# The second attention: loops over query head groups instead of key heads

### Which function is being tuned?

```python
q = (x @ Wq + bq)      # 112 x 512
k = (ctx @ Wk + bk)    # 375 x 128
v = (ctx @ Wv + bv)    # 375 x 128
q = q.reshape(b, l, KVH, GROUPS, HD).transpose(0, 2, 3, 1, 4)   # KVH 8, GROUPS 4, HD 16
k = k.reshape(b, s, KVH, HD).transpose(0, 2, 1, 3)
v = v.reshape(b, s, KVH, HD).transpose(0, 2, 1, 3)
scores = jnp.einsum('bkgld,bksd->bkgls', q, k) / sqrt(HD) + mask[:, :, None]
attn = jax.nn.softmax(scores, axis=-1)
out = jnp.einsum('bkgls,bksd->bkgld', attn, v).transpose(0, 3, 1, 2, 4).reshape(b, l, H)
x = out @ Wo + bo + x
return (x - mu) / jnp.sqrt(var + EPS) * gamma + beta
```

### What does the change do?

The loop runs over 8 units, (query group j, half a of the key heads), j outermost. One unit still has 4 scores of 112x375, 4 exponentials and 3 turned tiles. The group's sums, value products, scaling, splitting and its share of the output projection stand inside the loop; the last group's stand behind it. The queries of a group are written four times side by side (q_four: the first group by VectorE, the others by GpSimd), turned by 4 transposes, and parted in low and high rows by one ScalarE and one VectorE instruction. The selecting matrix, its load and its products are gone. GpSimd widens the sums. The scores have 2 banks instead of 3. The second half of the output is stored from ScalarE's queue.

The diff, mostly its added lines; the removed ones stand in the kernel above:

```diff
--- before.py
+++ after.py
+LAST = len(UNITS) - 1
...
+PT_TILES = 9
...
+PT_ACT = [(u, t) for u in range(len(UNITS)) for t in range(NT) if t == 0 or t == 2 and u % 4 == 3]
+PT_DVE = [(u, t) for u in range(len(UNITS)) for t in range(NT) if (u, t) not in PT_ACT]
...
+        pT1 = [raw_flat[:, RAW_FREE + i * J * S:RAW_FREE + (i + 1) * J * S] for i in range(PT_TILES)]
+        q_low = pT_s[:, :, :, :].rearrange("p s l t -> p (s l t)")[:, 0:2 * PAIRS * S].rearrange("p (i n) -> p i n", i=2)
+        qr_ps = (proj[(NUMBER["Q1", 0, 0] + 2) % 3], y_ps, o_ps, y_ps)
+        o1_ps = (t_ps, o_ps)
+        q_four = (ctx_raw[0:S, 0:D], ctx_raw[0:S, D:2 * D], hn[:, :], ctx_raw[0:S, 0:D])
+        z_four = q_row
+        z_ps = (t_ps, o_ps, t_ps, s_ps[1])
+        y1_ps = (s_ps[0], s_ps[1])
...
-            sp.dma_start(pick_raw, pick_d).then_inc(pick_loaded, 16)
-            for half in range(2):
-                cols = slice(half * D // 2, (half + 1) * D // 2)
-                sp.wait_ge(fin, half + 2)
-                sp.dma_start(out_d[:, cols], x_sb[:, cols]).then_inc(out_stored, 16)
+            sp.wait_ge(fin, 2)
+            sp.dma_start(out_d[:, 0:D // 2], x_sb[:, 0:D // 2]).then_inc(out_stored, 16)
...
+            for j in range(1, J):
+                pool.wait_ge(proj_out, NUMBER["Q1", 0, 0] + j // 2 + 1)
+                if j == J - 1:
+                    pool.wait_ge(qr_mm, 1)
+                pool.wait_ge(four, j)
+                pool.tensor_copy(q_four[j].rearrange("s (k r d) -> s k r d", k=KV, r=4),
+                                 q_sb[:, j * P:(j + 1) * P].rearrange("s (k d) -> s k d", k=KV).unsqueeze(2).broadcast_to([S, KV, 4, HS])
+                                 ).then_inc(four, 1)
+
...
+                                 zsum1[:, j, :].unsqueeze(2).broadcast_to([S, KV, HS])).then_inc(z_wide, 1)
...
-            def pick_matrix(w):
-                if w == 0:
-                    act.wait_ge(pick_loaded, 16)
-                    act.activation(pick[:, :], pick_raw, ACT.Copy).then_inc(pick_out, 1)
...
+            def queries1_low(j):
+                act.wait_ge(qr_mm, j + 1)
+                after(act, qh_dve, j - 1)
+                act.activation(q_low[:, j % 2, :], qr_ps[j][:, 0:PAIRS * S], ACT.Identity, scale=par[:, P_LOWQ:P_LOWQ + 1]
+                               ).then_inc(q_part, 1)
+
+            def exps1(u, cs):
+                j, a = UNITS[u]
+                for c in cs:
+                    act.wait_ge(max1_done, PAIRS * u + c + 1)
+                    i = unit_probs(u, c)
                     act.activation(p_sb[:, i, 0:T], p_sb[:, i, 0:T], ACT.Exp, bias=nmax1[:, i:i + 1], scale=-1.0,
+                                   accum_out=zsum1[:, j, 2 * c + a:2 * c + a + 1]).then_inc(exp1, 1)
+
+            def probs1_out(u, t):
+                if (u, t) in PT_ACT:
+                    n = NT * u + t
+                    act.wait_ge(t1_mm, n + 1)
+                    after(act, pv1_mm, n - PT_TILES + 1)
+                    act.activation(pT1[n % PT_TILES], proj[t][:, 0:PAIRS * S], ACT.Copy).then_inc(pt1_act, 1)
+
+            def sums1_out(j):
+                act.wait_ge(z_mm, j + 1)
+                act.activation(z_sb[:, j, :], z_ps[j][:, S:2 * S], ACT.Copy).then_inc(z_out, 1)
+
+            def heads1_hi(j):
+                act.wait_ge(o_norm, j + 1)
+                act.activation(oT_s[:, 0, j, :], wide[:, j, :], ACT.Identity, bias=par[:, P_BV1:P_BV1 + 1]).then_inc(o_hi, 1)
+
+            queries1_low(0)
+            exps1(0, range(0, 2))
+            queries1_low(1)
+            exps1(0, range(2, 4))
 
...
+            for u, (j, a) in enumerate(UNITS):
+                if a and j:
+                    sums1_out(j - 1)
+                if u < LAST:
+                    exps1(u + 1, range(0, 1))
+                if a and j:
+                    heads1_hi(j - 1)
+                probs1_out(u, 0)
+                if u < LAST:
+                    exps1(u + 1, range(1, 3))
+                probs1_out(u, 1)
+                probs1_out(u, 2)
+                if u in (0, 2):
+                    queries1_low(u // 2 + 2)
+                if u < LAST:
+                    exps1(u + 1, range(3, 4))
+            sums1_out(J - 1)
+            heads1_hi(J - 1)
+            act.wait_ge(fin, 3)
+            act.dma_start(out_d[:, D // 2:D], x_sb[:, D // 2:D]).then_inc(out_stored, 16)
...
+            def queries1_turn(j):
+
+                pe.wait_ge(four, j + 1)
+                if j == 2:
+                    pe.wait_ge(v1_out, NT)
+                if j == 3:
+                    pe.wait_ge(qh_dve, 2)
+                for c in range(PAIRS):
+                    mm = pe.transpose(qr_ps[j][:, c * S:(c + 1) * S], q_four[j][:, c * P:(c + 1) * P], ident[0:S, 0:S])
+                mm.then_inc(qr_mm, 1)
+
+            def scores1(u, c):
+                j, a = UNITS[u]
+                n = PAIRS * u + c
+                if a + c == 0:
+                    pe.wait_ge(qh_dve, j + 1)
                 if n == 0:
                     pe.wait_ge(proj_out, NUMBER["K1", 0, PAIRS - 1] + 1)
                     pe.wait_ge(pads, 7)
                 if n == 1:
                     pe.wait_ge(v1_out, 1)
+                after(pe, max1_done, n - 1)
+                pe.matmul(s_ps[n % 2][0:S, 0:T1], qh_all[:, j, c, :], kh_all[:, c, a, :],
                           start=True, stop=True).then_inc(s1_mm, 1)
 
...
+            def probs1_turn(u, t):
                 if t == 0:
+                    pe.wait_ge(exp1, PAIRS * (u + 1))
+                if u:
+                    wait_probs(pe, u - 1, t)
+                for c in range(PAIRS):
+                    mm = pe.transpose(proj[t][:, c * S:(c + 1) * S], p_sb[:, unit_probs(u, c), t * P:(t + 1) * P],
                                       ident[0:S, 0:S])
                 mm.then_inc(t1_mm, 1)
 
+            def heads1_out(u, t):
+                j, a = UNITS[u]
+                if u + t == 0:
                     pe.wait_ge(v1_out, NT)
+                if a + t == 0:
+                    if j == 1:
+                        pe.wait_ge(qh_dve, 3)
+                    after(pe, o_norm, j - 1)
+                wait_probs(pe, u, t)
                 rows = P if t < NT - 1 else T - (NT - 1) * P
                 for c in range(PAIRS):
+                    mm = pe.matmul(o1_ps[j % 2][2 * HS * c:2 * HS * (c + 1), 0:S], v_wide[0:rows, t, 2 * c + a, :],
+                                   pT1[(NT * u + t) % PT_TILES][0:rows, c * S:(c + 1) * S],
+                                   start=(a + t == 0), stop=(a == 1 and t == NT - 1))
                 mm.then_inc(pv1_mm, 1)
+
+            def sums1_turn(j):
+
+                pe.wait_ge(z_wide, j + 1)
+                if j == J - 1:
+                    pe.wait_ge(max1_done, PAIRS * len(UNITS))
+                pe.transpose(z_ps[j][:, S:2 * S], z_four[:, j * P:(j + 1) * P], ident[0:S, 0:S]).then_inc(z_mm, 1)
+
+            def out1(j):
+                if j == 0:
+                    pe.wait_ge(qh_dve, J)
+                for l, r in ((0, 0), (0, 1), (1, 0)):
+                    if r == 0:
+                        pe.wait_ge(o_lo if l else o_hi, 2 * GROUPS + j + 1)
+                    else:
+                        wait_low(pe, ("LO", 0), j)
+                    mm = pe.matmul(y_ps[0:S, :], oT_s[:, l, j, :], weights(("LO", 0), r)[:, j, :],
+                                   start=(j + l + r == 0), stop=(j == J - 2 and l == 1))
+                if j == J - 2:
+                    mm.then_inc(y_mm, 1)
+
+            def out1_last(j):
+
+                pe.wait_ge(max1_done, PAIRS * len(UNITS))
+                for l, r, half in ((0, 0, 0), (0, 1, 0), (0, 0, 1), (0, 1, 1), (1, 0, 0), (1, 0, 1)):
+                    if l + r + half == 0:
+                        pe.wait_ge(o_hi, 2 * GROUPS + j + 1)
+                        wait_low(pe, ("LO", 0), j)
+                    elif l and half == 0:
+                        pe.wait_ge(o_lo, 2 * GROUPS + j + 1)
+                    cols = slice(half * D // 2, (half + 1) * D // 2)
+                    mm = pe.matmul(y1_ps[half][0:S, 0:D // 2], oT_s[:, l, j, :], weights(("LO", 0), r)[:, j, cols],
+                                   start=(l + r == 0), stop=(l == 1))
+                    if l:
+                        mm.then_inc(y_mm, 1)
 
             turn_x(0)
             values1(1, range(0, 2))
             turn_x(1)
             values1(1, range(2, 4))
             queries1(0)
+            queries1(1, range(0, 2))
             queries1_turn(0)
+            queries1(1, range(2, 4))
+            scores1(0, 0)
+            scores1(0, 1)
             values1(2, range(0, 2))
             queries1_turn(1)
+            scores1(0, 2)
             values1(2, range(2, 4))
             scores1(0, 3)
+            for c in range(PAIRS):
+                scores1(1, c)
+            for u, (j, a) in enumerate(UNITS):
+                for i in range(PAIRS):
+                    if i < NT:
```

(166 more changed lines are left out.)

254 lines of the change are left out of this document (27 added, 227 removed).

### What does the profiler show before the change?

One profiled execution on the slowest core, in us unless ns is written; L12 is line 12 of the kernel. 1 busy time (PEld: TensorE's weight loads), 2 busy tenths in 40 slices (PEclk: granted clock), 3 DMA queues, 4 the chain that ended last, 5 costly groups with the idle time before them and its releaser, 6 DMA issues.

```text
span 336.9 us, 5267 instructions; the slowest of 8 cores (329.3 to 336.9 us)
## 1 busy us (share of the span) xinstructions
PE 307.7 (91%) x1784; PEld 265.4 (79%) x1784; DVE 248.8 (74%) x523; ACT 210.6 (63%) x487; POOL 135.8 (40%) x148
## 2 busy tenths in 40 slices
PE   2748999999999999999999999999988999998972
PEld 2636898899889989978988998998887788976552
DVE  2587578786686887796886685868888699289944
ACT  3481567757476866565686574677658758379940
POOL 0355157286046416024351760761427820870001
PEclk9977999999999999999999999999999799999998
DMA  6994761743635383330734634345543288300000
GB/s 147 317 267 132 271 236 24 262 136 130 230 96 190 125 273 120 137 118 24 261 126 152 227 147 157 125 135 201 192 139 123 114 262 308 113 0 0 2 0 28
DMA packets 9849, 50.92 MB, mean 151 GB/s; under 512 B 1336, under 2 KB 2312, under 8 KB 4336
## 3 DMA queue, kind: packets, MB, share of 16 engines
q1 hardware_dynamic: 9568, 50.57, 45.0%
q0 software_dynamic: 256, 0.03, 0.1%
HBM read 50.33 MB, written 0.23 MB: 150 GB/s over the span
## 4 chain that ended last, share of the span: by engine, by line
PE 64%; issue 10%; DVE 8%; DMA 6%; POOL 5%; ACT 3%; SPq 2%; POOLq 0%; DVEq 0%; ACTq 0%
PE bank L790 55%; DMA w_raw<-in_w 6%; PE bank L866 4%; PE bank L848 3%; POOL w_split L392 3%; DVE w_split L1256 3%; DVE hb_s L1256 2%; PE bank L868 2%; POOL w_split L451 1%; DVE p_all L1284 1%; ACT w_split L467 1%; SPq L304 1%; PE bank L831 1%; DVE v_s L1256 1%; POOL w_split L447 1%
## 5 line engine op out<-in xcount | busy, mean ns | idle before, releaser
L392 POOL TENSOR_TENSOR w_split<-w_raw,w_split 128x512 fp32r<-128x512 f32 x72 | 93.1, 1320 | 54.8 <-ACT w_split L467 52.4
L467 ACT ACTIVATE w_split<-w_raw 128x512 fp32r<-128x512 f32 x168 | 93.1, 626 | 15.9 <-DMA w_raw<-in_w 13.6
L790 PE MATMUL bank<-ctx_s,w_split 128*128 128x376 f32 x396 | 77.5, 342 | 3.7 <-DVE kT_s L1266 3.1
L790 PEld LDWEIGHTS bank<-ctx_s,w_split 128*128 128x128 f32 x396 | 68.3, 191 | 4.9 <-DVE kT_s L1266 3.3
L1256 DVE TENSOR_TENSOR w_split<-w_raw,w_split 128x512 fp32r<-128x512 f32 x96 | 67.4, 744 | 6.0 <-ACT w_split L467 6.0
L790 PE MATMUL bank<-w_split,ctx_s 128*128 128x512 f32 (+1 forms) x288 | 71.1, 396 | 0.0
L790 PEld LDWEIGHTS bank<-w_split,ctx_s 128*128 128x128 f32 (+1 forms) x288 | 52.7, 186 | 11.8
L790 PE MATMUL bank<-w_split,hb_s 128*112 128x512 f32 x144 | 39.2, 424 | 4.3 <-DVE hb_s L1256 4.3
L383 POOL DMA_DIRECT2D v_s<-vbias_s x8 | 4.6, 570 | 81.1 <-DVE v_s L1256 81.1
L790 PEld LDWEIGHTS bank<-w_split,hb_s 128*112 128x112 f32 x144 | 26.2, 189 | 12.7 <-DVE hb_s L1256 4.9
L488 ACT ACTIVATE p_all<-bank,nmax 112x376 f32<-112x376 f32 x32 | 18.2, 571 | 18.2 <-DVE nmax L1277 18.2
(11 more groups left out here) (137 smaller groups left out, 477.5 us busy)
## 6 DMA issues: line engine op xcount, KB each, us to landing
w_raw<-in_w SPq DMA_DIRECT2D x42, 1024.0 KB, 5.2
q_row<-in_qrow SPq DMA_DIRECT2D x9, 224.0 KB, 6.0
w_raw<-in_w SPq DMA_DIRECT2D x4, 256.0 KB, 6.8
bo<-in_rows SPq DMA_DIRECT2D x1, 896.0 KB, 13.8
ctx_raw<-in_ctx SPq DMA_DIRECT2D x4, 187.5 KB, 5.6
bo<-in_gb SPq DMA_DIRECT2D x1, 448.0 KB, 8.4
p_all<-in_pick SPq DMA_DIRECT2D x1, 264.0 KB, 7.9
p_all<-in_wv SPq DMA_DIRECT2D x1, 256.0 KB, 7.1
```

The source lines that it names most:

```text
L392: pool.tensor_tensor(lo, full, f32(hi), ALU.subtract).then_inc(w_lo_pool, 1)
L467: act.activation(hi, full, ACT.Copy).then_inc(w_hi, 1)
L790: mm = pe.matmul(out, l(a), r(b), start=(i == 0 and k == 0), stop=(i == len(pairs) - 1 and k == len(PASSES) - 1))
```

### What were the times without the change?

| | before |
|---|---|
| device time, median of 3 (range) | 339.68 us (337.7 to 339.71) |
| the profiled execution: its time | 338.88 us |
| its span (slowest core) | 336.9 us |
| spans of the 8 cores | 329.3 to 336.9 us |
| busy share PE / DVE / ACT / POOL | 91% / 74% / 63% / 40% |
| busy in 300 to 320 us of the span (20 us) PE / DVE / ACT / POOL | 18.02 / 19.69 / 20.00 / 0.85 us |
| exponentials of the second attention | 32, from 298.26 us |

### Did it help?

The kernel now needs 2.0% more time.

The change made the kernel slower: 345.99 us (345.36 to 346.17) against 339.69 us before (337.7 to 339.92), a ratio of 1.0195 with the 95% interval [1.0155, 1.0236]. The forecast was 337.6 us.

The account below looks back on a forecast made before the run. The prediction took ScalarE to set the pace of the last 44 us, with VectorE as full. Terms of minus 1.3, plus 2.9, minus 3.9, minus 0.3 and plus 0.5 us gave about minus 2.1: 337.6 us, range 334.8 to 340.4.

Parts of the forecast that it names:

- The start: From projected queries to first exponential: 3.6 us instead of 4.9 through fewer steps and no selecting products, minus 1.3 us.
- The loop's added work: In the loop of exponentials: query copies, a tile copy and small pairs add about 2.9 us on ScalarE, VectorE about the same.
- The waits in the loop: Three nearly full engines in fixed order, with two score banks instead of three, lose some 0.5 us in new waits.
- The end: From last exponential to last statistics: about 6.7 us instead of 10.6, as less work remains there, minus 3.9 us.
- The second output queue: At the output store: storing from two queues may give minus 0.3 us.
- The strongest case for slower: In the loop: TensorE becomes the bound, ScalarE waits 0.6 us in each of 8 units, plus 4.8 us; kernel 342.4 us.

### Why was the prediction wrong?

The main cause: the loop of the 32 exponentials, timed from the first one's start to the last one's end (the stretch), grew from 22.45 to 30.84 us on a core at full TensorE clock. More than half of that growth, 4.64 us, is idle time of ScalarE that didn't exist before; the other 3.75 us are work added to ScalarE. The runs trace half of the idle time to the order of the work in engines that each run their queue in order. Each query group's tail (turning and copying of the sums, scaling, splitting, projection) now stands between the maxima and exponentials of the next units, and the exponentials run only one unit ahead of the turned tiles instead of two. With both put back as they had been, and nothing left out, the stretch was 26.94 us and ScalarE's idle time 2.31 us; with the tails alone put back the stretch was 29.23 us, with the order alone 29.09 us. The amount of work on TensorE or on ScalarE doesn't explain it: with the linear function in place of the exponentials ScalarE had 5.0 us less to do and the stretch was 1.2 us shorter; with two thirds of the value products left out TensorE had 3.7 us less to do and it was 0.7 us shorter, and with that and the order of the exponentials put back it was no shorter than with the order alone (29.04 and 29.09 us). VectorE's work, 26.01 us in the stretch instead of 21.50, was never cut by itself (with the tails and the order put back it was 24.28): for the idle time that remains it is a rival that stands untested.

Point by point:

- The start. Forecast: the shorter way of the queries brings the first exponential 1.3 us earlier. Right in kind and too large: 0.95 us, from the projected queries (3.94 us instead of 4.89) and also from the copy of the turned input on cores compared like with like. The slowest cores of the two profiles differ by 0.5 us, as the one after had to wait for the split of a weight ahead of its query products and the one before had not.
- The loop's added work. Forecast 2.9 us on ScalarE and about the same on VectorE; measured 3.75 us (26.20 us busy instead of 22.45) and 4.5 us. Terms a little too small.
- The waits in the loop. This is the step that failed: "Three engines, all nearly full and in fixed order, with two score banks instead of three, should lose some 0.5 us in new waits." ScalarE's new waits are 4.64 us. The forecast had named the condition and then priced it by a guess. The missing score bank alone, tried in the kernel before, lengthened the stretch by 0.75 us, from 22.45 to 23.20, and the kernel's time by nothing measurable.
- The end, from the last exponential to the last statistics. Forecast 3.9 us shorter; it is 2.8 us shorter (to the start of the statistics 7.39 instead of 10.15 us, to their end, as the forecast counted, 7.82 instead of 10.58). It had counted one unit's 12 narrow value products there. The trace shows 24, with two records for each, as the value products run one unit behind the turned tiles: 4 each at 326.06, 326.92 and 327.78 us and 12 from 329.05 us (core 0). The last group's small steps still wait for one another: ScalarE waits 1.55 us for the last scaled head.
- The second output queue: the time from the last statistics on was 5.94 us on the slowest core instead of 6.04, 0.1 us for the forecast 0.3.
- Not forecast: TensorE's granted clock fell in the loop on six of eight cores (0.72 of full in one 5 us window of the slowest core), and the stretch was 1.0 us longer there, 1.5 on one. Full is the upper of its two levels, 2.4 GHz, and 0.72 is a mean with the lower, 1.2 GHz. TensorE was busy for 4.17 us of the slowest core's 5 us before the fall, from 295 to 300 us, and for 3.68 us of the 5 in which it fell. The two cores that kept the full clock had the same at the same place of the stage, 4.18 and then 3.62 us, so what tips it isn't settled here. In the kernel before, where no core shows the fall, it was 4.82 and 4.09 us. The Trainium skill, page "TensorE: Matmul & The Clock Gate", section "What's actually happening", says that the throttled state is the default and that activity releases it. The trace agrees in direction, as TensorE was less busy there than before the change, and it does not tell the six cores from the two.

Against the forecast of 2.1 us less, the sum measured in the traces is 6.0 us more. Of these 8.1 us, 4.1 are the waits, 0.9 the added work, 0.8 the start (0.5 us gained between the slowest cores), 1.1 the end, 0.2 the output and 1.0 the clock.

The strongest case for slower came closer, and its wait was nearly right in size by luck. It said that TensorE, with narrow value products and projections in each unit, becomes the bound and makes ScalarE wait 4.8 us, so that the kernel takes 342.4 us; the idle time was 4.64 us. But the reason isn't borne out: TensorE's busy time did rise to 27.57 us of 30.84, and with two thirds of the value products gone the stretch was still 30.15 us; with tails and order put back, leaving them out changed it by 0.17 us. Where TensorE's work is put does matter. Making the three value products of a unit in one go, all work kept, gave a stretch of 29.66 us and an end of 6.82 us, together 1.75 us less. Four lines of TensorE's timeline in the kernel after (core 0), turned tile, score, value product, turned tile:

```profile
304.19 0.60 PE L1145 MATMUL bank<-ident,p_all 112*128 112x112 f32 x4
304.56 0.41 PE L1136 MATMUL bank<-kT_s,v_s 128*112 128x376 f32 x1
304.89 0.40 PE L1160 MATMUL bank<-w_raw,v_wide 128*32 128x112 f32 x8
305.22 0.60 PE L1145 MATMUL bank<-ident,p_all 112*128 112x112 f32 x4
```

And with the value products of a unit in one go (core 5):

```profile
302.92 0.55 PE L1145 MATMUL bank<-ident,p_all 112*128 112x112 f32 x4
303.24 0.40 PE L1136 MATMUL bank<-kT_s,v_s 128*112 128x376 f32 x1
303.48 0.55 PE L1145 MATMUL bank<-ident,p_all 112*128 112x112 f32 x4
...
304.66 0.79 PE L1160 MATMUL bank<-w_raw,v_wide 128*32 128x112 f32 x24
305.38 0.60 PE L1122 MATMUL bank<-ident,ctx_raw 112*128 112x112 f32 x4
```

The steps follow one another by 0.37, 0.33 and 0.33 us; where no value product stands between, it is 0.32 and 0.24 us, so 0.14 us go with each change from full weight tiles to 32-column ones and back, if a value product itself takes 0.33 us. By the run in one go, with two such changes less in each of seven units and 1.73 us less of TensorE's busy time, it is 0.12 us. The Trainium skill, page "TensorEngine Tiling (Array Packing)", section "Key Properties", says that changing the tiling mode drains the engine. The trace shows a cost at these changes, 0.12 to 0.14 us, and not what it consists of.

A high busy share is no proof of a bound: TensorE was busy for 89% of the stretch, and 3.7 us less of its work gave 0.7 us. The Trainium skill, page "Trainium Kernel Development and Optimization", section "Best Practices", says to judge the distance to the roofline by MFU (the share of peak arithmetic reached) and the busy share of weight loads, and not by that of matmuls. In this stretch the two shares do differ, 27.57 us for matmuls and 18.56 us for weight loads.

What stays open: of the 8.4 us, 3.9 went with the tails and the order of the exponentials, 2.3 of them idle time and 1.6 ScalarE's work that moved behind the loop; 0.75 is the price of two score banks in the kernel before. The remaining 3.7 us include 2.2 us of ScalarE's work that was left in place (24.63 us busy against 22.45, among it three wide query copies where one selection copy went), and waits, mostly for VectorE's maxima. They were not isolated. Two more things of the diff were not tried alone: the turned tiles have three banks instead of four, and TensorE's queue has each turned tile ahead of the score instead of behind it. No kernel made from the one after reached the time before: of the 3.9 us that the stretch gave back, the end took 2.5.

### What carries over to other kernels?

When several engines are nearly full and run fixed queues, moving a short dependent chain (copy, scale, split) into the loop can cost more than its busy time, as here: each link stands in front of another engine's main work. Price such a move by following one pass through all queues, counting for each instruction what stands ahead of it, and keep the main work as far ahead as it was. To find out whether an engine with 90% busy time is the bound, take work from it and see whether the time falls by about as much; if it doesn't, take the next suspect away as well, as two limits can hide each other.

### What was not expected of the hardware?

Before, eight records of 32-column value products at 448 columns each follow within 0.89 us (core 0):

```profile
317.04 0.96 PE L1191 MATMUL bank<-w_raw,v_wide 128*32 128x448 f32 x8
317.93 0.43 PE L1158 MATMUL bank<-kT_s,v_s 128*112 128x376 f32 x1
```

After, at 112 columns, it is 0.33 us (304.89 to 305.22 us): a quarter of the columns takes 0.37 of the time. With three such calls in one go it is 0.72 us for all 24 records, 0.24 us for eight, 0.27 of the time. And the same stage shows a lower TensorE clock on six of eight cores after the change, on none before, with 1.0 to 1.5 us more in the stretch.
